# Local attention of a four-block kernel: one projection for queries and keys, the rotation's halves exchanged by VectorE, projections in two PSUM banks in turn

## The chip, the cores and the metric

The kernel runs on one core of one Trainium2 chip. The metric is the device time of one execution in microseconds (us). A core has five engines that run their own instruction queues in order and meet only at semaphores: PE (TensorE, matmuls), DVE (VectorE), ACT (ScalarE), POOL (GpSimd) and SP (SyncE, which issues DMAs here). PE reads SBUF and writes PSUM, which has 8 banks of 128 x 512 fp32. DVE and ACT read PSUM.

## What is computed

The reference is a model of four blocks, each with a layernorm and two branches. The change touches one branch of the first block only, two layers of local attention with a gated MLP behind it. Cut to what matters:

```
def _layer(x, wqkv, qs, ksc, wo, lg, lb, w1, b1, w2, b2):
    h = shift_token(x)
    q, k, v = split(h @ wqkv, 3)                 # 8 heads of 64
    q = l2norm(q) * qs
    k = l2norm(k) * ksc
    q, k = rotary_xpos(q, k)
    o = local_attention(q, k, v)                 # windows of 64 tokens, each sees itself and the one before
    x = x + o @ wo
    h = layernorm(shift_token(x)) * lg + lb
    a, g = split(h @ w1 + b1, 2)
    return x + (a * gelu(g)) @ w2 + b2

def rotate_half(x):
    x1, x2 = split(x, 2)
    return concatenate([-x2, x1])

def rotary_xpos(q, k):
    q = q * cos * scale + rotate_half(q) * sin * scale
    k = k * cos / scale + rotate_half(k) * sin / scale
```

Everything here is fp32. rotate_half pairs element i of a head with element i + 32 (64 elements a head).

## The kernel before

The kernel is one hand-ordered program: each phase is a function with one block per engine, and every wait on a semaphore is written out. There is no scheduler. The change is in `window_phase`, which works on transposed data: the 128 partitions of a tile are channels (for queries and keys two heads of 64), the 512 columns are tokens.

**Units and slots.** The phase has 16 units of 512 tokens (2 layers x 4 sequences x 2 halves). Each unit has 4 slots of 128 tokens, so attention runs in slots x = 0 to 63. All engines walk the same loop over x from -4 on, with r = x % 4. While slot x does attention for its unit, the engines also prepare the next unit (`prep_of`: queries, keys, values) and run the MLP of an earlier one (`hidden_of`, `centre_of`). The first preparation, x = -4 to -1, has no attention beside it; the last unit has no preparation beside it.

**Preparing queries and keys.** A unit needs 8 pairs n (4 for keys, 4 for queries). For each pair PE makes two projections in `pair` (L863 and L866): `wqk` into bank 4, and `wsw`, the same weights with the two halves of each head exchanged, into bank 5. ACT squares bank 4 (`square`, L1094, into `wa_sq`), from which PE sums norms (`square_sums`, L875). DVE in `rotate` multiplies bank 4 by scale and cosine table (L1244) and bank 5 by the exchanged scale and the signed sine table (L1247). POOL adds the two products (`add`, L1399) into `wa_kt` or `wa_qt`. `take` on PE makes a projection wait until the readers of the bank's last content are done: bank 4 for `wq_sq` and the first rotation product of the pair before, bank 5 for the second product of the pair before.

**Where the pairs stand.** Slots with r = 0, 1 and 2 hold pairs 0 to 2, 3 to 5 and 6 to 7; r = 3 has none, it projects values (L883) and spreads the norms (L889, L897).

**The attention of slot x.** PE: mask and scores (L912, L917) into banks 0 and 1, once the exponentials of slot x-1 have left them. DVE: maximum (L1256, then L1258). ACT: 8 exponentials (`exps`, L1108). DVE: reciprocal of the sums (L1265). POOL: division (L1409). In the next slot PE turns the probabilities in two halves (`turn`, L927), ACT copies each (`turned`, L1100), and PE applies the values (L940). ACT copies that out (`outputs`, L1117), and a slot later PE projects it (L950).

**ACT's order within a slot.** For r = 0 and 1: turned, square, turned, square, exps, outputs, (for r = 0 the first gelu, L1148), square, (the other two gelus). For r = 2: turned, square, exps, turned, square, outputs.

**MLP on PE.** In r = 0 `hidden` makes three chunks of two projections (L985, L986). The first chunk uses banks 6 and 7, the second banks 2 and 3, the third banks 6 and 7 again, so it waits for the first gelu (ACT) and `gated` (DVE, L1316) of chunk 0. The second waits for `outputs` of the slot before, which reads bank 3.

Of the kernel before, what the change touches and what calls it, by code (L numbers as in the profile page):

```python
# [31 lines left out]
class Core:  # L32
# [14 lines left out]
    def sb(self, ctx, name, shape, dt=F32):  # L47
        return ctx.enter_context(self.nc.sbuf_tensor(name, shape, dt))
# [691 lines left out]
def window_phase(c):  # L740
# [14 lines left out]
    HID_BANKS = [(6, 7), (2, 3), (6, 7)]

# [18 lines left out]
    with ExitStack() as ctx:  # L775
        sb = lambda n, shape, dt=F32: c.sb(ctx, f"wa_{n}", shape, dt)
        wqk = sb("wqk", [P, 2, 2, BLK])
        wsw = sb("wsw", [P, 2, 2, BLK])
        wv = sb("wv", [P, 2, BLK])
        wo = sb("wo", [P, 2, NPAIR, P])  # L780
        w1 = sb("w1", [P, 2, 2 * HID])
        w2 = sb("w2", [P, 2, 3, P])
        qks = sb("qks", [P, 2, 4])
        lnc = sb("lnc", [P, 2, 3])
        b1 = sb("b1", [P, 2, 3, 2])
        tab = sb("tab", [P, 4, T])
# [28 lines left out]

        @block.sync
        def _(sp):
            for dst, src in ((wqk[:, 0], d["wa_wqk"][0]), (wsw[:, 0], d["wa_wsw"][0]), (qks[:, 0], d["wa_qks"][0]),
                             (tab[:, :, 0:BLK], d["c_tab"][:, :, 0:BLK]), (gather[:, :, :], d["c_wgather"]),
                             (root[:, 0:2, :], d["c_wband"]), (qks[:, 1], d["wa_qks"][1])):  # L820
                sp.dma_start(dst, src).then_inc(s["wa_first"], 16)
            for dst, src in ((wv[:, 0], d["wa_wv"][0]), (spread[:, :, :], d["c_wspread"]),
                             (wo[:, 0], d["wa_wo"][0]), (rowsel[:, :, :], d["c_wrow"]), (tab[:, :, BLK:T], d["c_tab"][:, :, BLK:T]),
                             (w1[:, 0], d["wa_w1"][0]), (w2[:, 0], d["wa_w2"][0]), (lnc[:, 0], d["wa_lnc"][0]), (b1[:, 0], d["wa_b1"][0]),
                             (lnc[:, 1], d["wa_lnc"][1]), (b1[:, 1], d["wa_b1"][1]),
                             (wqk[:, 1], d["wa_wqk"][1]), (wsw[:, 1], d["wa_wsw"][1]), (wv[:, 1], d["wa_wv"][1]),
                             (wo[:, 1], d["wa_wo"][1]), (w1[:, 1], d["wa_w1"][1]), (w2[:, 1], d["wa_w2"][1])):
                sp.dma_start(dst, src).then_inc(s["wa_w"], 16)
            sp.wait_ge(s["wa_set"], 6)
            low = [0, 0]  # L830
            for w in range(UNITS):

                k = w % 2
                sp.wait_ge(s["wv_c"], 4 * w + 4)
                if w >= 2:
                    sp.wait_ge(s["wb_o"], 4 * (w - 1))
                sp.dma_start(vlow[64:P, k, :, :], v[0:64, k, :, :]).then_inc(s[f"wv_low{k}"], 16)
                sp.dma_start(vlow[0:64, k, 1:4, :], v[64:P, k, 0:3, :]).then_inc(s[f"wv_low{k}"], 16)
                if k:
                    sp.dma_start(vlow[0:64, 1, 0, :], v[64:P, 0, 3, :]).then_inc(s["wv_low1"], 16)  # L840
            sp.wait_ge(s["wv_low0"], 32 * UNITS // 2)
            sp.wait_ge(s["wv_low1"], 48 * UNITS // 2)

        @block.tensor
        def _(pe):
# [22 lines left out]

            def square_sums(w, n):
# [337 lines left out]
        def _(dve):  # L1207
# [1941 lines left out]
def more_constants(np):  # L3149
    f = np.float32  # L3150
    o = {}
# [65 lines left out]
    return o  # L3217


def halves_swapped(np, w):  # L3220

    w = w.reshape(w.shape[:-1] + (w.shape[-1] // 64, 2, 32))
    return w[..., ::-1, :].reshape(w.shape[:-3] + (-1,))


def more_layout(np, x):
    o = {}
    w = x["L0_ffn_wqkv"]
# [12 lines left out]
    b1[:, :, :HID] = x["L0_ffn_b1"].reshape(2, 2, HID)
# [127 lines left out]
```

## Time and profile before

| | us |
|---|---|
| runs of the kernel | 4858.39, 4867.31, 4883.55 (median 4867.31) |
| the profiled execution | 4858.6 |
| its span | 4856.8 |
| the phase that is changed | about 967 to 1930 of the span |
| one unit of it in steady state | 55.2 |

| engine | busy, us | share of the span |
|---|---|---|
| PE | 3788.2 | 78% |
| DVE | 2674.0 | 55% |
| ACT | 1944.9 | 40% |
| POOL | 759.1 | 16% |

The page gives busy time by engine, the TensorE clock that was granted in 40 slices (in tenths of full speed), and groups of instructions by line. The trace behind it gives single instructions with start, duration and the idle time before them with its releaser. 1.00 in the clock column of a stretch is TensorE's level of 2.4 GHz and 0.50 is 1.2 GHz. The ends of matmuls are modelled and overlap the next start, so for PE starts are read, not ends. One fp32 projection of 128 x 512 has two records (two passes).

### The profile page before, as it was taken

How to read it: one execution, taken by the hardware profiler on the slowest of the kernel's cores; microseconds unless marked ns; L12 is line 12 of the kernel's file. 1: busy time of each engine (PE TensorE's matmuls, PEld its weight loads, DVE VectorE, ACT ScalarE, POOL GpSimd, SP SyncE). 2: the span in 40 equal slices, each digit the busy share in tenths (PEclk: the TensorE clock that was granted, in tenths of full speed). 3: DMA queues.
4: the chain of work that ended last, by engine and by line, in shares of the span. 5: the costliest groups of instructions: out<-in, count | busy, mean ns of one | idle time of the engine just before them, and what ended most of it. 6: DMA issues, size and time to landing. Idle time of an engine off the chain costs nothing. (4 is left out here: it accounts for less than half of the span.)

```text
span 4856.8 us, 60006 instructions
## 1 busy us (share of the span) xinstructions
PE 3788.2 (78%) x21565; PEld 1654.5 (34%) x21565; DVE 2674.0 (55%) x5833; ACT 1944.9 (40%) x4050; POOL 759.1 (16%) x836
## 2 busy tenths in 40 slices
PE   4699999789999996799948989967745206676677
PEld 1122222145555553344312323324512103333334
DVE  4687788345555552444422323336775686676674
ACT  0376677646666664222206655523310001121120
POOL 1123232233333441000011121210000000000000
PEclk6799999989999998899969999979956557687788
DMA  2323222020100000000032232420000000000000
GB/s 60 55 75 73 57 74 48 22 68 18 25 18 18 18 18 14 30 1 0 0 49 34 44 63 33 58 38 1 0 5 3 21 0 1 0 1 1 1 0 18
DMA packets 79061, 129.14 MB, mean 27 GB/s; under 512 B 23106, under 2 KB 36970, under 8 KB 76610
## 3 DMA queue, kind: packets, MB, share of 16 engines
q1 hardware_dynamic: 64706, 103.74, 9.5%
q0 software_dynamic: 14080, 21.80, 3.3%
q8 instruction: 164, 2.69, 0.2%
q14 instruction: 111, 0.91, 0.1%
HBM read 92.30 MB, written 16.78 MB: 22 GB/s over the span
## 5 line engine op out<-in xcount | busy, mean ns | idle before, releaser
L679 DVE TENSOR_REDUCE fa_mx<-ps 128x2 f32<-128x1024 f32 x512 | 600.6, 1218 | 158.5 <-PE ps L554 156.1
L649 ACT ACTIVATE fa_pt<-ps 128x512 f32<-128x512 f32 x1024 | 534.0, 604 | 188.0 <-PE ps L575 185.6
L1888 ACT ACTIVATE gq_pt<-ps 128x512 f32<-128x512 f32 (+2 forms) x752 | 365.6, 579 | 353.4 <-PE ps L1828 351.8
L575 PE MATMUL ps<-fa_q,fa_k 75*128 75x512 bf16 x1024 | 314.8, 390 | 21.7 <-DMA fa_q<-fa_mp 16.3
L584 PE MATMUL ps<-fa_pt,fa_vt 128*9 128x512 f32 x2048 | 271.4, 602 | 0.5 <-ACT fa_otb L638 0.4
L2904 POOL TENSOR_TENSOR ls_mzb<-ls_mtb,ls_diag 128x512 f32<-128x512 f32 x8 | 10.1, 1261 | 1549.4 <-DVE ls_mtb L3033 1549.4
L1828 PE MATMUL ps<-gq_q,gq_k 72*128 72x512 bf16 (+2 forms) x752 | 229.1, 379 | 0.0
L1108 ACT ACTIVATE wa_sm<-ps,wa_nmx,wa_qsc 128x128 f32<-128x128 f32 x512 | 226.2, 466 | 0.4
L2143 ACT ACTIVATE moe_b_ga<-ps 128x512 f32<-128x512 f32 x144 | 86.0, 597 | 342.1 <-PE ps L2089 342.0
L554 PE MATMUL ps<-fa_km,fa_qm 64*128 64x512 bf16 x1024 | 173.2, 405 | 56.2 <-DVE fa_mx L679 28.9
L575 PEld LDWEIGHTS ps<-fa_q,fa_k 75*128 75x128 bf16 x1024 | 79.0, 97 | 352.5 <-ACT fa_pt L649 240.9
L1843 PE MATMUL ps<-gq_pt,gq_vb 128*9 128x512 f32 (+2 forms) x1504 | 196.7, 590 | 0.0
L1827 PE MATMUL ps<-gq_far,gq_eye 128*128 128x384 bf16 (+2 forms) x304 | 111.0, 367 | 108.5 <-DMA gq_k<-ga_scratch 108.5
L2829 PE MATMUL ps<-ls_vb,ls_mtb 32*32 32x128 f32 x352 | 21.5, 415 | 220.5 <-DVE ls_mtb L3028 220.5
L2225 DVE TENSOR_TENSOR moe_b_ga<-moe_b_ga,ps 128x512 f32<-128x512 f32 x128 | 88.0, 687 | 189.3 <-PE ps L2104 129.6
L2873 ACT ACTIVATE me_ga<-ps 128x512 f32<-128x512 f32 x128 | 75.6, 597 | 252.1 <-PE ps L2753 252.0
L1244 DVE SCALAR_TENSOR_TENSOR wa_rot<-ps,wa_qks,wa_tab 128x512 f32<-128x512 f32 x128 | 96.0, 750 | 132.5 <-ACT wa_sq L1094 132.5
L2769 PE MATMUL ps<-me_hsb,me_w 128*128 128x512 f32 x256 | 153.6, 684 | 10.2 <-DVE me_hsb L2975 9.6
L863 PE MATMUL ps<-wa_h,wa_wqk 128*128 128x512 f32 x256 | 136.9, 616 | 29.8 <-DVE wa_h L1224 18.0
L1409 POOL TENSOR_TENSOR wa_sm<-wa_sm,wa_rtot 128x1024 f32<-128x1024 f32 x64 | 121.4, 1896 | 245.5 <-DVE wa_rtot L1265 245.5
L2088 PE MATMUL ps<-moe_b_h,moe_b_w 128*128 128x512 f32 x288 | 154.2, 617 | 5.9 <-DVE moe_b_hs L2227 5.9
L1100 ACT ACTIVATE wa_pt<-ps 128x512 f32<-128x512 f32 x128 | 76.9, 601 | 187.3 <-PE ps L927 187.3
(445 smaller groups left out, 7498.2 us busy)
## 6 DMA issues: line engine op xcount, KB each, us to landing
gq_q<-ga_scratch POOLq DMA_DIRECT2D x48, 256.0 KB, 18.9
fa_q<-fa_scratch SPq DMA_DIRECT2D x144, 64.0 KB
fa_k<-fa_scratch SPq DMA_DIRECT2D x144, 64.0 KB
fa_qm<-fa_scratch SPq DMA_DIRECT2D x256, 32.0 KB
fa_km<-fa_scratch SPq DMA_DIRECT2D x256, 32.0 KB
fa_rs<-fa_ratio POOLq DMA_DIRECT2D x128, 64.0 KB, 2.5
wa_vlow<-wa_v SPq DMA_DIRECT2D x16, 512.0 KB, 4.4
fa_scratch<-fa_qp SPq DMA_DIRECT2D x24, 256.0 KB, 2.8
```

The costliest lines, as they stand in the source:

```text
L554: last = nc.tensor.matmul(out(j), qm[half, G % 2, two, t * P:(t + 1) * P], km[half, G % 2, two, i * BLK:(i + 1) * BLK], start=True, stop=True,
L575: nc.tensor.matmul(ps[:, 4 + n % 3, :], k[0:KROWS, h, t * P:(t + 1) * P], q[0:KROWS, h, i * BLK:(i + 1) * BLK], start=True, stop=True).the ...
L584: last = nc.tensor.matmul(ps[32 * j:32 * j + 9, 7, :], v[:, G // NG0 % 2, t, GRP * (G % NG0) + j, :], pt[:, rr % 2, j, :], start=(t == 0), ...
L649: nc.scalar.activation(pt[:, rr % 2, j, :], ps[:, 4 + n % 3, :], ACT.Exp, scale=scale).then_inc(s["fa_exp"], 1)
L679: nc.vector.tensor_reduce(mx[:, G % 2, t, 2 * two:2 * two + 2, i], pair(at), AX, ALU.max, negate=True).then_inc(s["fa_dve"], 1)
L863: nc.tensor.matmul(ps[:, 4, :], wqk[:, w // 8, x, p * P:(p + 1) * P], here, start=True, stop=True).then_inc(s["wq_pr"], 1)
L1108: ins = nc.scalar.activation(sm[:, x % 2, e, :], ps[:, e // 4, e % 4 * P:(e % 4 + 1) * P], ACT.Exp, scale=qsc[:, x // 4 % 2, x % 4, e:e + ...
L1828: nc.tensor.matmul(out, k6[0:72, u % 2, j, k0:k0 + nk], q6[0:72, u % 2, GQ * j:GQ * (j + 1), q0:q0 + nq], start=not masked, stop=True).the ...
L1843: last = nc.tensor.matmul(ps[32 * j:32 * j + 9, 4 + no % 2, 0:4 * nq], v[0:nk, u % 3, k, j, :], pt[0:nk, R % 2, j, 0:4 * nq], start=bool(f ...
L1888: nc.scalar.activation(pt[0:nk, R % 2, j, 0:4 * nq], ps[0:nk, n % 4, 0:4 * nq], ACT.Exp, scale=float(8) ** -0.5).then_inc(s["gq_exp"], 1)
L2088: nc.tensor.matmul(ps[:, 2 + n % 2, :], w1[:, e, f], h[:, it % 2, :], start=True, stop=True)
L2769: nc.tensor.matmul(ps[:, 7, :], w2[:, n // 2, n % 2, :], hs[:, n % 2, :], start=(n == 0), stop=(n == 2 * NE - 1)).then_inc(s["me_out"], 1)
```

## The change

The rows of each head are laid out so that the partner of every row stands 16 rows away in the same group of 32 (`pairs_near`, applied to weights, scales and tables on the host). Then one projection suffices: `rotate` multiplies the bank by the sine table into a new tile `sins`, by the cosine table into `rot`, and a stream_shuffle of VectorE exchanges the rows 16 apart of `sins` into the second half of `rot`. The sine table has its signs set for the place before the exchange. `wsw` and its two DMAs go, `qks` has half the columns, and the projections go to banks 4 and 5 in turn. The bank is given back after the square and both products of the pair two before. The shuffle reads SBUF and doesn't hold a bank. POOL's add waits, as before, for both halves of `rot`, thus for the shuffle. Cut to its core:

```diff
-    LOADS, FIRST = 17, 7
+    LOADS, FIRST = 16, 6
...
-        wsw = sb("wsw", [P, 2, 2, BLK])
...
+        sins = sb("sins", [P, 2, BLK])
...
-            for dst, src in ((wqk[:, 0], d["wa_wqk"][0]), (wsw[:, 0], d["wa_wsw"][0]), (qks[:, 0], d["wa_qks"][0]),
+            for dst, src in ((wqk[:, 0], d["wa_wqk"][0]), (qks[:, 0], d["wa_qks"][0]),
...
-                take(4, ("wq_sq", N + 1), ("wq_rot", 2 * N + 1))
-                nc.tensor.matmul(ps[:, 4, :], wqk[:, w // 8, x, p * P:(p + 1) * P], here, start=True, stop=True
-                                 ).then_inc(s["wq_pr"], 1)
-                take(5, ("wq_rot", 2 * N + 2))
-                nc.tensor.matmul(ps[:, 5, :], wsw[:, w // 8, x, p * P:(p + 1) * P], here, start=True, stop=True
+                bank = 4 + n % 2
+                take(bank, ("wq_sq", N + 1), ("wq_sin", N + 1), ("wq_rot", 2 * N + 1))
+                nc.tensor.matmul(ps[:, bank, :], wqk[:, w // 8, x, p * P:(p + 1) * P], here, start=True, stop=True
                                  ).then_inc(s["wq_pr"], 1)
...
-                act.wait_ge(s["wq_pr"], 2 * (8 * w + n) + 1)
+                act.wait_ge(s["wq_pr"], 8 * w + n + 1)
...
                 dve.wait_ge(s["wq_sq"], N + 1)
-                nc.vector.scalar_tensor_tensor(rot[:, N % 2, 0, :], ps[:, 4, :], qks[:, w // 8, 2 * x:2 * x + 1],
-                                               tab[:, 2 * x, half], ALU.mult, ALU.mult).then_inc(s["wq_rot"], 1)
-                dve.wait_ge(s["wq_pr"], 2 * N + 2)
-                nc.vector.scalar_tensor_tensor(rot[:, N % 2, 1, :], ps[:, 5, :], qks[:, w // 8, 2 * x + 1:2 * x + 2],
-                                               tab[:, 2 * x + 1, half], ALU.mult, ALU.mult).then_inc(s["wq_rot"], 1)
+                bank, scale = ps[:, 4 + n % 2, :], qks[:, w // 8, x:x + 1]
+                nc.vector.scalar_tensor_tensor(sins[:, N % 2, :], bank, scale, tab[:, 2 * x + 1, half], ALU.mult, ALU.mult
+                                               ).then_inc(s["wq_sin"], 1)
+                nc.vector.scalar_tensor_tensor(rot[:, N % 2, 0, :], bank, scale, tab[:, 2 * x, half], ALU.mult, ALU.mult
+                                               ).then_inc(s["wq_rot"], 1)
+
+                dve.wait_ge(s["wq_sin"], N + 1)
+                nc.vector.stream_shuffle(rot[:, N % 2, 1, :], sins[:, N % 2, :], [i ^ 16 for i in range(32)]).then_inc(s["wq_rot"], 1)
...
+def pairs_near(np, w):
+
+    w = w.reshape(w.shape[:-1] + (w.shape[-1] // 64, 2, 2, 16))
+    return w.swapaxes(-2, -3).reshape(w.shape[:-4] + (-1,))
```

PE's queue at the start of a slot with r = 0, before (ps is a PSUM bank, wa_h the tokens, wa_sm the probabilities to be turned, wa_xc the MLP's input; the brackets name the semaphores waited for):

```order
L927 MATMUL ps<-ident,wa_sm 128x128 [waits wb_tc,wb_p]
L927 MATMUL ps<-ident,wa_sm 128x128 x3
L863 MATMUL ps<-wa_h,wa_wqk 128x512 [waits wq_kn]
L866 MATMUL ps<-wa_h,wa_wsw 128x512 [waits wq_kn]
L927 MATMUL ps<-ident,wa_sm 128x128 [waits wb_tc,wb_p]
L927 MATMUL ps<-ident,wa_sm 128x128 x3
L863 MATMUL ps<-wa_h,wa_wqk 128x512 [waits wq_rot,wq_sq]
L866 MATMUL ps<-wa_h,wa_wsw 128x512 [waits wq_rot]
L940 MATMUL ps<-wa_pt,wa_vlow 64x64 [waits wb_oc,wb_tc]
```

The same place on PE after the change (`pair` is L864 there, `turn` L925, the values L938):

```order
L925 MATMUL ps<-ident,wa_sm 128x128 [waits wb_tc,wb_p]
L925 MATMUL ps<-ident,wa_sm 128x128 x3
L864 MATMUL ps<-wa_h,wa_wqk 128x512 [waits wq_kn]
L925 MATMUL ps<-ident,wa_sm 128x128 [waits wb_tc,wb_p]
L925 MATMUL ps<-ident,wa_sm 128x128 x3
L864 MATMUL ps<-wa_h,wa_wqk 128x512 [waits wq_kn]
L938 MATMUL ps<-wa_pt,wa_vlow 64x64 [waits wb_oc,wb_tc]
```

One projection stands ahead of the second turn where two stood, and the second pair's projection waits for the keys of the last unit (`wq_kn`, bank 5) and no longer for the first pair's rotation.

DVE's queue around the end of a slot with r = 1 and the start of r = 2, before (wa_rtot is the reciprocal of the sums, wa_mx and wa_nmx the maximum):

```order
L1244 SCALAR_TENSOR_TENSOR wa_rot<-ps,wa_qks,wa_tab 128x512 [waits wq_sq,wq_add]
L1247 SCALAR_TENSOR_TENSOR wa_rot<-ps,wa_qks,wa_tab 128x512 [waits wq_pr]
L1256 TENSOR_REDUCE wa_mx<-ps 128x8 [waits wb_ex,wb_s]
L1258 TENSOR_TENSOR wa_nmx<-wa_mx,wa_qsc 128x8 [waits wa_dve]
L1273 TENSOR_TENSOR xnt<-xnt,ps 128x128 [waits wb_y]
```

The same place on DVE after:

```order
L1243 SCALAR_TENSOR_TENSOR wa_sins<-ps,wa_qks,wa_tab 128x512 [waits wq_sq,wq_add]
L1245 SCALAR_TENSOR_TENSOR wa_rot<-ps,wa_qks,wa_tab 128x512
L1249 STREAM_SHUFFLE wa_rot<-wa_sins 128x512 [waits wq_sin]
L1257 TENSOR_REDUCE wa_mx<-ps 128x8 [waits wb_ex,wb_s]
L1259 TENSOR_TENSOR wa_nmx<-wa_mx,wa_qsc 128x8 [waits wa_dve]
L1274 TENSOR_TENSOR xnt<-xnt,ps 128x128 [waits wb_y]
```

Each rotation has a third instruction, the shuffle, and the maximum of the next slot is queued behind it.

## Rows read from the trace of the kernel before

**Rows 1.** Stretches: from:to, length, busy PE, PEld, DVE, ACT, POOL, clock, DMA, GB/s.
```profile
1400.00:1500.00 100.00, 95.52 (x940) 53.99 (x938) 52.73 (x87) 65.45 (x175) 34.54 (x26) 1.00 0.10 21
```

**Rows 2.** Timeline of PE, one unit: start, duration, instruction, [idle before, releaser].
```profile
1443.32 0.59 PE L912 MATMUL ps<-wa_band,wa_identb 128*128 128x512 bf16 x2 [0.63 <-ACT wa_sm L1108]
...
1448.02 0.60 PE L927 MATMUL ps<-ident,wa_sm 128*128 128x128 f32 x4
1448.96 1.10 PE L863 MATMUL ps<-wa_h,wa_wqk 128*128 128x512 f32 x2 [0.34 <-DVE wa_rot L1244]
...
1457.53 1.09 PE L985 MATMUL ps<-wa_xc,wa_w 128*85 128x512 f32 x2 [0.19 <-DVE wa_hg L1316]
...
1459.32 0.59 PE L912 MATMUL ps<-wa_band,wa_identb 128*128 128x512 bf16 x2
...
1463.19 1.02 PE L863 MATMUL ps<-wa_h,wa_wqk 128*128 128x512 f32 x2
1464.06 1.02 PE L866 MATMUL ps<-wa_h,wa_wsw 128*128 128x512 f32 x2
...
1474.03 0.60 PE L912 MATMUL ps<-wa_band,wa_identb 128*128 128x512 bf16 x2
...
1482.74 0.34 PE L940 MATMUL ps<-wa_pt,wa_vlow 128*64 128x64 f32 x4 [0.75 <-ACT wa_pt L1100]
...
1485.24 0.61 PE L912 MATMUL ps<-wa_band,wa_identb 128*128 128x512 bf16 x2
...
1498.52 0.59 PE L912 MATMUL ps<-wa_band,wa_identb 128*128 128x512 bf16 x2 [0.63 <-ACT wa_sm L1108]
```

**Rows 3.** Timeline of ACT, the same unit.
```profile
1450.59 0.45 ACT L1108 ACTIVATE wa_sm<-ps,wa_nmx,wa_qsc 128x128 f32<-128x128 f32 x1
...
1468.89 0.46 ACT L1108 ACTIVATE wa_sm<-ps,wa_nmx,wa_qsc 128x128 f32<-128x128 f32 x1
...
1471.95 0.48 ACT L1108 ACTIVATE wa_sm<-ps,wa_nmx,wa_qsc 128x128 f32<-128x128 f32 x1
...
1478.58 0.45 ACT L1108 ACTIVATE wa_sm<-ps,wa_nmx,wa_qsc 128x128 f32<-128x128 f32 x1
...
1497.81 0.48 ACT L1108 ACTIVATE wa_sm<-ps,wa_nmx,wa_qsc 128x128 f32<-128x128 f32 x1
```

**Rows 4.** Timeline of DVE, end of slot r = 1, start of r = 2.
```profile
1473.61 0.75 DVE L1244 SCALAR_TENSOR_TENSOR wa_rot<-ps,wa_qks,wa_tab 128x512 f32<-128x512 f32 x1 [0.24 <-ACT wa_sq L1094]
1474.28 0.74 DVE L1247 SCALAR_TENSOR_TENSOR wa_rot<-ps,wa_qks,wa_tab 128x512 f32<-128x512 f32 x1
1475.73 1.22 DVE L1256 TENSOR_REDUCE wa_mx<-ps 128x8 f32<-128x1024 f32 x1 [0.71 <-PE ps L917]
1476.99 0.17 DVE L1258 TENSOR_TENSOR wa_nmx<-wa_mx,wa_qsc 128x8 f32<-128x8 f32 x1
```

**Rows 5.** Shuffles of a later phase by tile (ns min/median/max); a fp32 TENSOR_TENSOR over 512.
```profile
L3015 DVE STREAM_SHUFFLE ls_row<-ls_fb x372: 266/310/318, 3813.0 to 4741.2; 128x132 f32<-128x132 f32 x124, 128x99 f32<-128x99 f32 x62
...
L3030 DVE STREAM_SHUFFLE ls_row<-ls_fb x12: 160/166/166, 3856.0 to 4743.1; 128x4 f32<-128x4 f32 x8, 128x3 f32<-128x3 f32 x4
...
3600.74 0.69 DVE L2408 TENSOR_TENSOR ql_tmp<-ql_tmp,ql_qb 128x512 f32<-128x512 f32 x1
```

**Rows 6.** Stretches around idle PE in this phase, columns as in rows 1.
```profile
1021.80:1023.90 2.10, 0.00 (x0) 0.01 (x1) 0.10 (x1) 2.10 (x11) 0.00 (x0) 1.00 0.00 0
1023.90:1027.90 4.00, 3.98 (x54) 2.83 (x55) 2.91 (x5) 0.36 (x1) 3.12 (x2) 0.60 0.00 0
...
1058.90:1065.40 6.50, 6.10 (x53) 4.67 (x50) 4.38 (x7) 1.25 (x5) 3.34 (x2) 0.50 0.26 61
...
1840.00:1845.00 5.00, 3.23 (x8) 1.21 (x8) 1.70 (x3) 3.67 (x7) 1.90 (x1) 1.00 0.00 0
```

**Rows 7.** Timeline of PE in the first preparation, pairs 6 and 7.
```profile
997.19 1.10 PE L863 MATMUL ps<-wa_h,wa_wqk 128*128 128x512 f32 x2 [0.42 <-DVE wa_rot L1244]
...
999.92 1.10 PE L863 MATMUL ps<-wa_h,wa_wqk 128*128 128x512 f32 x2 [0.42 <-DVE wa_rot L1244]
```

More of the change, by code:

```diff
@@ L745, in window_phase @@
     NT = 4 * UNITS
-    s = c.signals(wa_w=1, wa_first=1, wa_set=1, wq_h=1, wq_pr=1, wq_sq=1, wq_rot=1, wq_add=1, wq_sum=1, wq_root=1, wq_inv=1, wq_qt=1, wq_qs=1,
+    s = c.signals(wa_w=1, wa_first=1, wa_set=1, wq_h=1, wq_pr=1, wq_sq=1, wq_sin=1, wq_rot=1, wq_add=1, wq_sum=1, wq_root=1, wq_inv=1, wq_qt=1, wq_qs=1,
                   wq_sp=1, wq_kn=1, wq_pre=1, wv_ps=1, wv_c=1, wv_low0=1, wv_low1=1,
@@ L782, in window_phase @@
         w2 = sb("w2", [P, 2, 3, P])
-        qks = sb("qks", [P, 2, 4])
+        qks = sb("qks", [P, 2, 2])
         lnc = sb("lnc", [P, 2, 3])
@@ L825, in _ @@
                              (lnc[:, 1], d["wa_lnc"][1]), (b1[:, 1], d["wa_b1"][1]),
-                             (wqk[:, 1], d["wa_wqk"][1]), (wsw[:, 1], d["wa_wsw"][1]), (wv[:, 1], d["wa_wv"][1]),
+                             (wqk[:, 1], d["wa_wqk"][1]), (wv[:, 1], d["wa_wv"][1]),
                              (wo[:, 1], d["wa_wo"][1]), (w1[:, 1], d["wa_w1"][1]), (w2[:, 1], d["wa_w2"][1])):
@@ L1090, in square @@
             def square(w, n):
-                act.wait_ge(s["wq_pr"], 2 * (8 * w + n) + 1)
+                act.wait_ge(s["wq_pr"], 8 * w + n + 1)
                 if 8 * w + n >= 4:
                     act.wait_ge(s["wq_sum"], 8 * w + n - 3)
-                nc.scalar.activation(sq[:, n % 4, :], ps[:, 4, :], ACT.Square).then_inc(s["wq_sq"], 1)
+                nc.scalar.activation(sq[:, n % 4, :], ps[:, 4 + n % 2, :], ACT.Square).then_inc(s["wq_sq"], 1)
             def turned(x, j):
@@ L3179, in more_constants @@
     for sc in (scale, 1 / scale):
-        tabs.append(np.concatenate([cos * sc] * 4, 1).T)
-        tabs.append(np.concatenate([-sin * sc, sin * sc] * 2, 1).T)
+        tabs.append(pairs_near(np, np.concatenate([cos * sc] * 4, 1)).T)
+        tabs.append(pairs_near(np, np.concatenate([sin * sc, -sin * sc] * 2, 1)).T)
     o["c_tab"] = np.stack(tabs, 1).astype(f)
@@ L3217, in more_constants @@
     return o
-def halves_swapped(np, w):
-    w = w.reshape(w.shape[:-1] + (w.shape[-1] // 64, 2, 32))
-    return w[..., ::-1, :].reshape(w.shape[:-3] + (-1,))
 def more_layout(np, x):
@@ L3229, in more_layout @@
     qk = w[:, :, 0:1024].reshape(2, P, 2, 512)
-    o["wa_wqk"], o["wa_wsw"], o["wa_wv"] = qk, halves_swapped(np, qk), w[:, :, 1024:]
+    o["wa_wqk"], o["wa_wv"] = pairs_near(np, qk), w[:, :, 1024:]
     o["wa_wo"] = x["L0_ffn_wo"].reshape(2, 4, P, P).transpose(0, 2, 1, 3)
@@ L3236, in more_layout @@
     qs, ks = x["L0_ffn_q_scale"], x["L0_ffn_k_scale"]
-    four = np.stack([qs, halves_swapped(np, qs), ks, halves_swapped(np, ks)], 2)
-    o["wa_qks"] = np.concatenate([four, four], 1)
+    both = np.stack([pairs_near(np, qs), pairs_near(np, ks)], 2)
+    o["wa_qks"] = np.concatenate([both, both], 1)
     o["wa_lnc"] = np.stack([x["L0_ffn_ln_g"], x["L0_ffn_ln_b"], x["L0_ffn_b2"]], 2)
```

## The prediction

> **What bounds the kernel now.** I read the table of the page first, then stretches, then the timeline of one unit on PE, ACT and DVE. The change touches one phase of some 960 us of 4857. There PE is busy 95.5 of 100 us at a granted clock of 1.00 (2.4 GHz), ACT 65, DVE 53 [rows 1]. So PE looks like the bound, but a busy PE is only half of it: the timeline shows how long each slot is and what it waits for. In one unit L912 opens slot 0 at 1443.32, slot 1 at 1459.32, slot 2 at 1474.03, slot 3 at 1485.24 and the next unit at 1498.52: slots of 16.00, 14.71, 11.21 and 13.28, in all 55.20 us [rows 2]. Two slots end on a chain through ACT: the next unit's L912 waits for the last exponential, and the values L940 of slot 2 wait for ACT's copy, which is queued behind the exponentials [rows 2].
>
> **What goes from PE.** L866 starts 0.87 after L863 [rows 2], a projection costs 0.86 to 0.87, and 128 of them go. 128 x 0.86 = 110 us is the upper bound of the gain. I work it out slot by slot, since each has its own last wait.
>
> Slot 0. The second pair's L863 starts at 1448.96, held by the bank that DVE still reads. Without the L866 ahead of it the turn L927 starts at 1448.02 - 0.86 = 1447.16, takes 0.43 of issue, and the projection, now in the other bank, starts at 1447.59: 1.37 earlier. The square and the exponentials (first at 1450.59) follow by as much [rows 3]. From the exponentials the chain runs over the first gelu and its gated product to the third MLP chunk, L985 at 1457.53, which had to wait for DVE already [rows 2]. The two chunks and L912 follow. So slot 0 gains 1.37 and not 3 x 0.86. PE has two more idle spells of about 1 us here, one before the second chunk (bank 3 waits for ACT's outputs) and one before the third.
>
> Slot 1. On PE alone 14.71 - 3 x 0.86 = 12.13 us. But the exponentials, which start 9.57 after L912 (1468.89 - 1459.32), come only one L866 earlier, at 8.71; the eight starts take 3.06 (1468.89 to 1471.95), and L912 can start 0.71 after the last of them (1497.81 to 1498.52) [rows 2, 3]. That gives 12.48, later than PE's own: slot 1 gains 2.23.
>
> Slot 2. ACT does the copy of the first turn, the square of pair 6, the exponentials (1478.58), then the second copy, on which L940 at 1482.74 waits, 0.75 already [rows 2, 3]. No L866 stands ahead of any of these. Both L866 that go only lengthen that wait, to 2.5 us. Gain 0.
>
> Slot 3 has no pair. Gain 0.
>
> A unit thus gains 3.6 us. In 13 units the MLP runs along: 13 x 3.6 = 46.8. In the first two it doesn't, so slot 1 is ended by the exponentials before and after and gains only the 0.86 of one L866: 2 x 2.2 = 4.4. The last unit has no pairs.
>
> **What comes to DVE.** The two products start 0.67 apart [rows 4] and stay. The shuffle is new. Bounds: 0.31 for 132 columns is a floor; the slope from 4 to 132 columns, (310 - 166) / 128 = 1.13 ns, gives 0.74 for 512; an fp32 product over 512 in SBUF takes 0.69 [rows 5]. I take 0.71, nearest to the row with the same size, and 0.04 to the next start. As nothing shows a shuffle of 512, 1.22 us, the maximum over 1024 [rows 4], is my upper end. The load of its selection is in none of my terms: it lies beside the product ahead. The Trainium skill, VectorE: DVE Perf Modes, section on the perf-mode tier table, has some 2400 ns for a shuffle of 2048 elements and one element a cycle; an estimate from that page is 0.80 us for 512, and the sum below would be 1 us smaller. No run here shows that size.
>
> A rotation goes from 1.34 to 2.05 us of DVE, 128 times: 91 us more in an engine that is half idle. What is queued behind it? In slots 0 and 1 the reciprocal of the sums, which waits for the exponentials anyway. At the end of slot 1 the last rotation starts at 1473.61, 14.29 after L912, and 0.86 less after the change: 13.43. It ends at 15.48, that is 3.00 after the new start of slot 2. Then the maximum and the product behind it, 1.43 (1475.73 to 1477.16) [rows 4]: done at 4.43. The exponentials of slot 2 start at 4.55 (1478.58 - 1474.03). The shuffle is covered by 0.1 us. In slot 3 the inputs of the variance come 0.2 later with 0.3 to spare. POOL's add waits for the shuffle, but its results are read slots later.
>
> **First preparation.** Eight pairs run with nothing beside them, 2.73 apart (997.19 to 999.92), held by the single bank 4 [rows 7]. With two banks DVE sets the pace, 2.08. 8 x 0.65 = 5.2 us. Two loads of 512 KB less on SP's queue, one of them ahead of the start: between 0 and 1.5 us, taken as 0.
>
> **Sum at a clock that stays up**: 46.8 + 4.4 + 5.2 = 56.4 us.
>
> **What the clock takes back.** PE stood still for 2.10 us in this very phase, and in the 4.00 us that followed the granted clock was 0.60: 1.2 GHz for 3.2 of them, which costs PE 1.6 us of work [rows 6]. Elsewhere it was 0.50 for 6.50 us, worth 3.2. With two idle spells of under 1 us within five, PE busy 3.23 of 5.00, it stayed at 1.00 [rows 6]. The new spell in slot 2 (2.5 us, with small matmuls around it) is like the first case, those in slot 0 like the last. The work behind slot 2's spell (values, mean, scores, values' projections) is PE's own chain up to the exponentials of slot 3, so its delay isn't hidden. 15 units x 1.6 = 24 us. The Trainium skill, TensorE: Matmul & The Clock Gate, section on the failure mode of PSUM-queue cycling, says that a PE that idles briefly between groups of matmuls loses throughput to the clock going down and up. By that rule the time is this forecast and not the rival with a steady clock; the trace agrees where it shows 0.60 behind 2.10 us.
>
> 56.4 - 24 = 32.4 us. From the profiled execution: 4858.6 - 32.4 = 4826. The median of the three runs lies 8.7 above that execution, the lowest at it; a median of the changed kernel may lie as far off, so I add about half: **4830 us**.
>
> **The rivals.** (1) The clock holds: slot 2's spell doesn't bring it down, and the 56.4 us stand: 4802, with the same half 4806. For it: it was 1.00 throughout the steady phase [rows 1]. Against: no spell of over 1.1 us is in those units. (2) PE is the bound throughout, and all 110 us come: 4752. Against: the waits for ACT in slots 2 and 3. (3) The shuffle is dear or waits for more than its own input: at 1.22 us, 0.5 more each, slot 2's exponentials slip 0.4 and the inputs of the variance 0.5, about 1 us a unit, and the first preparation gives back 4: 19 us, so 4849, no change that can be told. (4) Slower than before: the clock goes down behind the spells of slot 0 too, or stays down as long as in the second case, 6.50 us a unit: 15 x 6.5 = 98 us back against 56 gained, with the same half 4904. It decides from 3.8 us lost in a unit; at 1.6 it doesn't. Against: dense work follows each spell, and with such work the clock came back after 3.2. (5) The change doesn't do what it says, for instance PE finds its banks held by the rotation two pairs back: with 2.05 us a rotation and at most three of them in 12 us a bank is free in time, so this has no weight of its own.
>
> **How the numbers follow.** 4830 (4814 to 4846) 50%; rival 1 22%; rival 2 3%; rival 3 15%; rival 4 10%. The range reaches from the low side of rival 1, 4795, over rival 3 to 4862 and leaves out rival 2, most of rival 4 and the tails. A measurement of this kernel can tell about 0.5%, 24 us, from no change, so faster means under 4843. Faster: 0.85 of the forecast, rivals 1 and 2: 0.67. Within: the rest of the forecast and rival 3: 0.23. Slower: 0.10.
>
> **What would show each step.** L912's distances in a steady unit: 14.6, 12.5, 11.2 and 13.3, the third and fourth longer by 1.6 together where the clock was down. L938 of slot 2 waits 2.5 us for ACT's copy. The clock column has 0.85 to 0.95 over the phase in place of 1.00. The shuffle lasts 0.69 to 0.74. The first pairs are 2.1 apart. The forecast is wrong if PE is busy 95% still, if the clock column stays at 1.00, or if the maximum of slot 2 ends later than 4.6 us after its L912.

## The result, and the profile after

The changed kernel takes 4808.34 us, median of 3 runs (4800.53 to 4809.84), against 4867.31: ratio 0.9884, 95% interval 0.9852 to 0.9917. It is faster, by 59 us where 37 were forecast. The profiled execution took 4800.53 us with a span of 4798.7.

From the page, the busy times and the row of the clock in 40 slices:

```profile
PE 3688.6 (77%) x21281; PEld 1603.9 (33%) x21309; DVE 2752.4 (57%) x6089; ACT 1942.6 (40%) x4050; POOL 760.0 (16%) x836
...
PEclk6799999989999998999969999979956556776788
```

Stretches of the phase, columns as in rows 1: all steady units (2 to 14), the stretch shown of before, and one place where the clock falls.

```profile
1095.99:1778.99 683.00, 607.20 (x6305) 349.79 (x6306) 446.87 (x826) 467.45 (x1275) 274.77 (x200) 0.99 0.09 20
...
1182.00:1185.20 3.20, 1.25 (x33) 1.18 (x34) 1.42 (x4) 2.44 (x11) 1.26 (x1) 0.99 0.00 0
1185.20:1188.60 3.40, 3.40 (x16) 0.68 (x19) 2.03 (x5) 1.18 (x2) 1.98 (x2) 0.51 0.00 0
```

```profile
1400.00:1500.00 100.00, 88.31 (x912) 51.32 (x912) 65.69 (x123) 70.25 (x195) 38.43 (x29) 1.00 0.10 21
```

Against rows 1, PE falls from 95.5 to 88.3 busy, DVE rises from 52.7 to 65.7: PE waits more although the phase is shorter. The granted clock falls in places (0.51 for 3.40 us behind a spell in which PE was busy 1.25 of 3.20), but over all steady units it is 0.99 in the mean.

Timeline of PE, one unit of after, answering to rows 2. L910 is the L912 of before, L864 the only projection, L938 the values:

```profile
1410.29 0.59 PE L910 MATMUL ps<-wa_band,wa_identb 128*128 128x512 bf16 x2 [0.62 <-ACT wa_sm L1106]
...
1414.68 1.02 PE L864 MATMUL ps<-wa_h,wa_wqk 128*128 128x512 f32 x2
...
1423.18 1.09 PE L983 MATMUL ps<-wa_xc,wa_w 128*85 128x512 f32 x2 [0.78 <-DVE wa_hg L1317]
...
1424.96 0.60 PE L910 MATMUL ps<-wa_band,wa_identb 128*128 128x512 bf16 x2
...
1437.39 0.59 PE L910 MATMUL ps<-wa_band,wa_identb 128*128 128x512 bf16 x2 [0.30 <-ACT wa_sm L1106]
...
1446.09 0.34 PE L938 MATMUL ps<-wa_pt,wa_vlow 128*64 128x64 f32 x4 [2.53 <-ACT wa_pt L1098]
...
1448.59 0.60 PE L910 MATMUL ps<-wa_band,wa_identb 128*128 128x512 bf16 x2
```

Slots 0 to 2 are 14.67, 12.43 and 11.20 us; the second projection has no wait left, slot 1 now ends on the exponentials, and the values of slot 2 wait 2.53 (0.75 in rows 2). ACT and DVE around slot 2, answering to rows 3 and 4; first ACT, then DVE:

```profile
1433.62 0.46 ACT L1106 ACTIVATE wa_sm<-ps,wa_nmx,wa_qsc 128x128 f32<-128x128 f32 x1
...
1441.93 0.45 ACT L1106 ACTIVATE wa_sm<-ps,wa_nmx,wa_qsc 128x128 f32<-128x128 f32 x1
...
1445.41 0.63 ACT L1098 ACTIVATE wa_pt<-ps 128x512 f32<-128x512 f32 x1
```

```profile
1438.32 0.75 DVE L1243 SCALAR_TENSOR_TENSOR wa_sins<-ps,wa_qks,wa_tab 128x512 f32<-128x512 f32 x1 [0.22 <-ACT wa_sq L1092]
1438.99 0.74 DVE L1245 SCALAR_TENSOR_TENSOR wa_rot<-ps,wa_qks,wa_tab 128x512 f32<-128x512 f32 x1
1439.65 0.01 DVE L1249 LOAD_MASK_SELECT wa_rot<-wa_sins  x1
1439.65 0.73 DVE L1249 STREAM_SHUFFLE wa_rot<-wa_sins 128x512 f32<-128x512 f32 x1
1440.28 1.22 DVE L1257 TENSOR_REDUCE wa_mx<-ps 128x8 f32<-128x1024 f32 x1
1441.53 0.23 DVE L1259 TENSOR_TENSOR wa_nmx<-wa_mx,wa_qsc 128x8 f32<-128x8 f32 x1
```

The maximum's product ends 4.37 after the slot's start (1441.76), the exponentials start at 4.54: the shuffle is covered. Of the 0.17 between them some 0.04 is the way from DVE to ACT (where the exponentials do wait for this product, in shuffle_twice below, they start 0.04 behind it), so 0.13 is to spare. All shuffles by line (ns, minimum, median, maximum):

```profile
L1249 DVE LOAD_MASK_SELECT wa_rot<-wa_sins x128: 2/13/27, 980.1 to 1765.1; - x128
L1249 DVE STREAM_SHUFFLE wa_rot<-wa_sins x128: 714/723/748, 980.1 to 1765.1; 128x512 f32<-128x512 f32 x128
```

First preparation, timeline of PE, answering to rows 7: 1.93 from pair to pair, 2.73 before.

```profile
988.10 1.10 PE L864 MATMUL ps<-wa_h,wa_wqk 128*128 128x512 f32 x2 [0.48 <-DVE wa_rot L1245]
990.03 1.10 PE L864 MATMUL ps<-wa_h,wa_wqk 128*128 128x512 f32 x2 [0.48 <-DVE wa_rot L1245]
```

**Where the time went.** A whole run is a coarse measure here. I call "the phase" what lies from the start of its first projection to the start of the MLP's last output product, and "the rest" the run's time less that. Before: phase 943.3, rest 3915.3. Of before there is one traced execution. After, in three profiled executions (the second and third were taken for the experiments below): phase 892.8, 896.5 and 899.4, rest 3907.8, 3925.5 and 3921.7. So the rest, whose code is the same but for two loads fewer, moves by 18 us from execution to execution; the runs below have up to 3933.0 in it. The phase gained 50.5, 46.8 and 43.9 against the one trace of before. In the first set of runs the rest happened to help. The experiments are therefore read from the slots and the phase first.

### The profile page after: what moved, and what is told of

Same layout as the page of the kernel before. It is cut to its first block and busy times, and to the rows that moved or that the text cites. A ratio compares the mean times of both kernels' runs of the same rounds, so it can differ in the third digit from the quotient of the medians.

```text
span 4798.7 us, 59722 instructions
## 1 busy us (share of the span) xinstructions
PE 3688.6 (77%) x21281; PEld 1603.9 (33%) x21309; DVE 2752.4 (57%) x6089; ACT 1942.6 (40%) x4050; POOL 760.0 (16%) x836
## 5 line engine op out<-in xcount | busy, mean ns | idle before, releaser
L2089 PE MATMUL ps<-moe_b_h,moe_b_w 128*128 128x512 f32 x288 | 154.2, 617 | 5.9 <-DVE moe_b_hs L2228 5.9
L1997 DVE TENSOR_SCALAR gq_otb<-ps 128x384 f32<-128x384 f32 (+2 forms) x76 | 45.9, 606 | 188.7 <-PE ps L1844 185.7
L864 PE MATMUL ps<-wa_h,wa_wqk 128*128 128x512 f32 x256 | 134.4, 609 | 24.8 <-DVE wa_h L1222 17.9
L2754 PE MATMUL ps<-me_hb,me_w 128*128 128x512 f32 x256 | 151.7, 685 | 0.0
L2090 PE MATMUL ps<-moe_b_h,moe_b_w 128*128 128x512 f32 x288 | 148.0, 596 | 0.0
```

The costliest lines, as they stand in the source:

```text
L2089: nc.tensor.matmul(ps[:, 2 + n % 2, :], w1[:, e, f], h[:, it % 2, :], start=True, stop=True)
L2754: nc.tensor.matmul(ps[:, 3 + n % 2, :], w1[:, n // 2, n % 2 * P:n % 2 * P + P], h[:, :], start=True, stop=True).then_inc(s["me_h_ps"], 1)
```

## The experiments

The distances between the starts of two slots (L910, the mask ahead of the scores) are the same to 0.02 us in all units whose clock stays up, but for slot 0, which is 0.6 to 0.7 longer in every second unit; the table gives the shorter one. So slots are compared to 0.02 us. "Drops" are steady units (13 in a run) with the clock at 0.50 in slot 2 or 3. Each ratio is to runs of before from the same set, whose medians were 4867.3 for after, 4861.7 for after_again, fill_spell, one_bank and no_shuffle, 4860.1 for second_kept, shuffle_twice and the two exps_later runs, and 4863.6 for the others.

| run | slots 0 to 3 without a drop, us | drops | units 2 to 14, us | phase, us | whole run, median us | ratio to before, 95% interval |
|---|---|---|---|---|---|---|
| before | 16.00 14.71 11.21 13.28 | 0 | 721.8 | 943.3 | | |
| after | 14.67 12.43 11.20 13.28 | 6 | 683.0 | 892.8 | 4808.3 | 0.9884 (0.9852 to 0.9917) |
| after_again | 14.68 12.43 11.20 13.28 | 6 | 683.0 | 896.5 | 4812.0 | 0.9894 (0.9874 to 0.9914) |
| after_third | 14.68 12.43 11.20 13.28 | 7 | 684.5 | 899.4 | 4823.9 | 0.9919 (0.9897 to 0.9940) |
| fill_spell | 14.68 12.43 11.20 13.28 | 0 | 674.1 | 882.7 | 4802.7 | 0.9892 (0.9850 to 0.9935) |
| fill_one | 14.68 12.44 11.20 13.28 | 1 | 675.9 | 890.6 | 4814.2 | 0.9899 (0.9857 to 0.9941) |
| one_bank | 16.67 14.02 11.20 13.28 | 8 | 735.5 | 972.0 | 4893.8 | 1.0058 (1.0029 to 1.0086) |
| second_kept | 15.55 13.78 11.22 13.28 | 8 | 719.2 | 937.4 | 4855.3 | 0.9995 (0.9979 to 1.0010) |
| no_shuffle | 14.68 12.43 11.20 13.28 | 7 | 684.5 | 896.3 | 4820.4 | 0.9907 (0.9883 to 0.9932) |
| shuffle_twice | 14.68 12.80 11.69 13.73 | 10 | 703.7 | 921.3 | 4848.2 | 0.9986 (0.9967 to 1.0005) |
| exps_later | 14.69 12.44 10.01 14.76 | 0 | 678.1 | 890.2 | 4801.3 | 0.9879 (0.9858 to 0.9901) |
| exps_later_centre | 14.68 12.43 10.01 13.88 | 0 | 666.4 | 880.3 | 4795.1 | 0.9865 (0.9839 to 0.9891) |
| divide_first | 14.68 12.43 10.01 13.28 | 0 | 658.6 | 869.2 | 4783.9 | 0.9839 (0.9818 to 0.9860) |
| sums_behind | 14.68 12.43 9.25 13.48 | 0 | 651.4 | 855.0 | 4772.4 | 0.9806 (0.9774 to 0.9838) |

Whole runs of the changed kernel were thus 59, 50 and 40 us under before in three sets, and its phase 44 to 51.

### What brings the clock down, and when

**The changed kernel again**, no edit.

> The changed kernel once more. In its first trace 6 of the 13 steady units (2 to 14) show a drop of the granted clock to 0.50 behind slot 2's spell of 2.5 us, and are 1.5 us longer. Theory (where the spell lies in time decides, not the program): about as many drops, 4 to 9, but in other units; units without one at 51.57 and 52.17 us. Rival (the program or the place in it decides): the same units 3, 6, 9, 11, 12 and 13. Both give about 4808 us; in the phase 51 us less than before between its first projection and the start of unit 15 and on to its end.

The same six units (3, 6, 9, 11, 12, 13), to 0.03 us. By this run alone the rival holds, that the program decides. The third execution was meant to confirm it:

> The changed kernel a third time, beside the three above on one chip. Theory (the units are set by the program's own timing): the drops lie in units 3, 6, 9, 11, 12 and 13 again, and the steady units 2 to 14 take 683.0 us. Rival: one or more of them in another unit.

It did the opposite: units 2, 3, 5, 8, 11, 13 and 14. Units 2 to 14 in that run:

```profile
1115.54:1800.02 684.48, 608.59 (x6305) 350.49 (x6306) 446.97 (x826) 467.48 (x1275) 274.77 (x200) 0.98 0.09 20
```

So the program and the place in it don't decide alone, and I had called my own theory fallen too early. That it is where a spell lies in time which decides is my reading and not shown: two patterns of units came up, and no_shuffle below has the second one, unit for unit. A drop costs 1.3 to 1.5 us a unit.

**The spell filled.**

```
+ for _ in range(2 if n == 7 else 0):
+     nc.tensor.matmul(ps[:, bank, :], wqk[...], here, start=True, stop=True)
```

> The last projection of a preparation (pair 7, in slot 2) is made three times into its own bank: 2 x 0.87 = 1.74 us of PE work that nobody needs, put into slot 2's idle spell of 2.5 us. Theory (the spell is idle PE that waits for ACT's copy behind the exponentials, and it is what brings the clock down): the spell shrinks to 0.8, the slots stay 14.67, 12.43, 11.20 and 13.28, no unit shows a drop, and the phase is 9 us shorter than the changed kernel's (6 drops of 1.5): 4799 us. Rival 1 (PE work in slot 2 is on the path): 1.74 a unit more, 15 x 1.74 = 26 us, 4834 us. Rival 2 (the drops come from elsewhere): as many drops as before, 4808 us.

```profile
1104.61:1778.70 674.09, 620.50 (x6358) 356.82 (x6358) 447.22 (x826) 467.47 (x1275) 274.86 (x200) 1.00 0.09 20
```

The values of slot 2 now wait 0.81:

```profile
1400.09 0.34 PE L940 MATMUL ps<-wa_pt,wa_vlow 128*64 128x64 f32 x4 [0.81 <-ACT wa_pt L1100]
```

No drop in 13 units, and they are 8.9 us shorter although PE is busy for 13.3 us more. In the steady units the theory holds to 0.1 us; the whole phase is 10 to 17 us shorter, as its start and its end differ too. With the loop at 1 in place of 2:

> Like the run that made pair 7's projection three times, but twice: slot 2's idle spell becomes about 1.7 us. Slots stay at 14.67, 12.43, 11.20 and 13.28. Theory (the clock's drops come from the length of the spell and from where it lies, which lets 2.5 us drop it in 6 of 13 units and 0.8 us in none): fewer than 6 of the 13 steady units with a drop, the phase 0 to 9 us shorter than the changed kernel's, 4800 to 4808 us. Rival (any spell over 1.1 us is as bad): as many drops, perhaps in other units.

One drop in 13, behind spells of 1.68. So 2.53 us is no sure drop and 1.68 no sure hold. With slot 2's spell changed alone, the longer one brought more drops; but its length is not all that counts, as the runs below show. In one_bank, where PE idles some 1.8 in slots 0 and 2 of a unit and 1.35 in slot 1, there were eight; in exps_later, with 1.34 and 1.40 in a unit, none; in second_kept, with the same 2.54 as here and more work around it, eight.

### Is it the projection or the bank?

**One bank**: `bank = 4` for all pairs on PE, ACT and DVE.

> The changed kernel with all projections in bank 4, in place of banks 4 and 5 in turn. Theory (the two banks carry most of it): in one bank the next projection must wait for both products of the one before it, 3.40 us from start to start (before: 2.73, it waited for the first product alone). In slot 0 the second projection, which stands ahead of the exponentials, starts 6.39 instead of 4.39 after the slot's start: slot 0 16.67; in slot 1 the fifth starts at 7.28 instead of 5.68: slot 1 14.03; slots 2 and 3 stay. That is 3.6 a unit, all that the change won there, so 13 x 3.6 + 2 x 3 + 8 x 1.47 = 65 us over the changed kernel, 4873 us, less up to 9 where the drops of the clock go: no faster than before. Rival (my prediction's steps: the projection that goes brings the time, the bank only 0.34 in slot 0 and 5 us in the first preparation): 13 x 0.34 + 12 = 16 us over the changed kernel, 4825 us.

Timeline of PE, first pairs of slot 0 and the second of slot 1:

```profile
1531.41 1.10 PE L864 MATMUL ps<-wa_h,wa_wqk 128*128 128x512 f32 x2 [0.46 <-issue]
1534.80 1.10 PE L864 MATMUL ps<-wa_h,wa_wqk 128*128 128x512 f32 x2 [1.85 <-DVE wa_rot L1245]
...
1552.36 1.10 PE L864 MATMUL ps<-wa_h,wa_wqk 128*128 128x512 f32 x2 [1.35 <-DVE wa_rot L1245]
```

The slots came as the theory had them, 16.67 and 14.02 (forecast 16.67 and 14.03), 3.39 from start to start, and the kernel is slower than before. The phase is 73 to 79 us longer than the changed kernel's three, where 65 were forecast (the whole run took 4894 and not 4873): the eight drops cost 14 and not 9, and the first preparation lost 7 more, since there the pairs are 4.33 apart and not 3.40, with projections of twice the length (a granted clock of 0.59 and 0.50 from 1000 to 1010 and to 1020):

```profile
1007.40 2.04 PE L864 MATMUL ps<-wa_h,wa_wqk 128*128 128x512 f32 x2 [1.71 <-DVE wa_rot L1245]
1011.73 2.05 PE L864 MATMUL ps<-wa_h,wa_wqk 128*128 128x512 f32 x2 [1.71 <-DVE wa_rot L1245]
```

**Two banks, with much of the projection work back.**

```
+ for _ in range(1 if n in (1, 2, 4, 5) else 0):
+     nc.tensor.matmul(ps[:, bank, :], wqk[...], here, start=True, stop=True)
```

> The changed kernel with one projection of 0.87 us that nobody needs ahead of pairs 1, 2, 4 and 5, into the bank that the true one then writes: two banks, but a good part of the projections that went are back, at about the places in slots 0 and 1 where the second ones stood. Theory (slot by slot, by the last wait): slot 0: only the one ahead of the exponentials counts, the other falls into an idle spell of 0.88: 14.67 + 0.87 = 15.54; slot 1: the exponentials would come at 9.58, but PE's own work is longer, 12.13 + 1.74 = 13.87; slots 2 and 3 as they were. 2.3 us a unit, 13 x 2.3 + 2 x 1.5 = 33 us over the changed kernel, 4841 us. Rival 1 (all PE work counts): 4 x 0.87 = 3.5 a unit, 4858 us. Rival 2 (the banks alone carry the gain): within 5 us of the changed kernel.

Slots 15.55 and 13.78 (forecast 15.54 and 13.87): the slot rule holds, and a unit is 1.4 shorter than before where the change alone has 3.6. But the whole run took 4855 and not 4841, since the clock took more than in the changed kernel: eight units with a drop, two of which took 57.27 in place of 54.42, in all 16 us (without drops units 2 to 14 would take 7 x 53.83 + 6 x 54.41 = 703.3). With that the gain in whole runs is gone (ratio 0.9995), and the phase is 6 us shorter than before. So one projection in a single bank gives less than nothing, and two banks with four of the eight second projections back give nothing that a whole run shows. Two banks with all eight back were not tried. Why there are more drops here, behind the same spell of 2.54, is open.

### What the shuffle costs

**Without it**: the product with the sines goes straight to its half of `rot`, and the pairs are not exchanged.

> Leaves out the exchange of the pairs: the second product is written straight to where the shuffle put it, so a rotation takes 1.34 us of DVE again and no wait between them. Theory (the shuffle is covered in the steady units): slots stay within 0.1 of 14.67, 12.43, 11.20 and 13.28, only the first preparation gains, 1.93 to about 1.5 from pair to pair, 3 to 4 us: 4804 us. Rival (the shuffle is on the path of slot 2 and slot 3): the exponentials of slot 2 come 0.6 sooner, up to 1.2 a unit with slot 3, 4808 - 4 - 16 = 4788 us.

Slots to 0.01 as in the changed kernel: in the steady units the shuffle costs nothing. The length of the part ahead of them differs by 6 us between executions, but the distance of the pairs there can be read:

```profile
999.84 1.10 PE L864 MATMUL ps<-wa_h,wa_wqk 128*128 128x512 f32 x2 [0.19 <-DVE wa_rot L1245]
1001.59 1.10 PE L864 MATMUL ps<-wa_h,wa_wqk 128*128 128x512 f32 x2 [0.29 <-ACT wa_sq L1092]
1003.23 1.10 PE L864 MATMUL ps<-wa_h,wa_wqk 128*128 128x512 f32 x2 [0.19 <-DVE wa_rot L1245]
```

They are 1.64 and 1.75 apart where the changed kernel has 1.93, so the shuffle costs about 0.24 a pair, 2 us in all and not the 3 to 4 forecast: without it PE's idle time ahead of a pair ends in turn on ACT's square and on DVE's product.

**Twice**: a shuffle into a tile `more` ahead of each.

> Each shuffle is made twice, the first time into a tile that nobody reads: a rotation takes 0.62 us more of DVE, 2.55 in place of 1.93. Theory (one shuffle just fits into slot 2, a second doesn't): the maximum's product in slot 2 ends at 4.99 instead of 4.37, so the exponentials start at 5.06 instead of 4.54, slot 2 takes 11.7; the inputs of the variance come 0.6 later against slot 3, slot 3 takes 13.9; slots 0 and 1 stay at 14.67 and 12.43; first preparation 5 us more. 15 x 1.1 + 5 = 21 us over the changed kernel, 4831 us. Rival (DVE has room, it is busy 66 of 100): all slots within 0.1, only the 5 us of the first preparation, 4813 us.

DVE and ACT in slot 2, and PE at the start of slot 1, of a unit without a drop:

```profile
1459.73 1.16 PE L949 MATMUL ps<-wa_ot,wa_wo 128*128 128x128 f32 x8 [0.46 <-DVE wa_hg L1321]
...
1475.20 0.23 DVE L1263 TENSOR_TENSOR wa_nmx<-wa_mx,wa_qsc 128x8 f32<-128x8 f32 x1
...
1475.47 0.46 ACT L1107 ACTIVATE wa_sm<-ps,wa_nmx,wa_qsc 128x128 f32<-128x128 f32 x1 [0.39 <-DVE wa_nmx L1263]
```

The slot began at 1470.44, so the exponentials start at 5.03 (forecast 5.06) and wait for the maximum, 0.49 later than with one shuffle: the 0.62 less the 0.13 that were to spare. Slots 2 and 3 grew by 0.49 and 0.45, and slot 1 by 0.37, which I had missed: PE's output projection waits there for a bank whose last reader, the gated product, stands behind the rotation of slot 0. 0.62 us more of DVE a rotation cost 1.3 a unit, and slot 2's spell, now 3.03, came with drops in 10 units: 4848 us in place of the 4831 forecast. DVE is 72% busy in the steady units of that run: the busy share doesn't tell that there is no room left.

### Taking the new wait away

The spell of slot 2 comes from an order on ACT: the second copy (L1098, on which the values wait) stands behind eight exponentials.

```
  # ACT, r == 2
+ turned(x - 1, 1)
  exps(x)
- turned(x - 1, 1)
  square(w, 7)
```

> ACT's order in slot 2: the second copy of the turned weights ahead of the exponentials, in place of behind them. Theory: the values start right behind the squares' sums, at 6.1 after the slot's start in place of 8.70, the exponentials 0.9 later; slot 2 then ends on the square of pair 7, at 10.0 instead of 11.20. But DVE's centring stands behind the last rotation, so the inputs of the variance come late and slot 3 grows by 1.0 to 1.3: within 8 us of the changed kernel, 4800 to 4816. Rival (slot 3 has room): 1.2 a unit less, 18 us, and no drops: 4781 us.

Slot 2 is 10.01, as forecast. Slot 3 takes the gain back and more (14.76), and PE shows what for:

```profile
1458.69 0.43 PE L966 MATMUL ps<-wa_xsq,mean_w 128*32 128x128 f32 x8 [1.40 <-ACT wa_xsq L1153]
```

```
  # DVE, r == 2
  totals(x)
+ centre(u)
  rotate(w, 7)
- centre(u)
```

> The same order on ACT, and on DVE the centring ahead of the rotation of pair 7. Theory: slot 2 at 10.0, slot 3 stays at 13.28; PE's longest idle spell in a unit falls from 2.5 to 1.5 us, so most drops of the clock go: 15 x 1.2 + 0 to 9 = 18 to 27 us under the changed kernel, 4781 to 4790 us. Rival 1 (slot 3 gets the wait in another place, through the last rotation, which now ends 0.7 later, and the maximum behind it): no gain, 4808 us. Rival 2 (a spell of 1.5 us brings the clock down as often or oftener): 4790 to 4800 us.

Better, but slot 3 has 13.88 and not 13.28, and the run 4795 us where 4781 to 4790 were forecast. The turn of its first copy has a new releaser, POOL:

```profile
1456.01 0.66 PE L925 MATMUL ps<-ident,wa_sm 128*128 128x128 f32 x4 [0.43 <-POOL wa_sm L1410]
```

```
  # POOL, r == 2
  add(w, 6)
+ divide(x)
  add(w, 7)
- divide(x)
```

> The order with the exponentials behind the second copy and the centring ahead, and on POOL in slot 2 the division ahead of the last pair's addition. In the run without this, slot 3 grew to 13.88, with 0.43 of idle PE ahead of the first turn, which waited for POOL's division. Theory: that wait goes, slot 3 takes 13.45, a unit 50.57 or 51.15: 15 x 0.43 = 6 us under that run, 20 to 28 us under the changed kernel, about 4788 us. Rival (slot 3 is set by the chain from the maximum over the inverses, which the late rotation of pair 7 delays): slot 3 stays at 13.88, 4795 us.

Slot 3 is 13.28 again, 0.17 better than forecast. PE in slot 2 still waits 1.34 for the last square, which is no longer needed before slot 3. With `square_sums(w, 7)` moved from the end of slot 2 to behind the scores of slot 3:

> As the run with the division first, and the sums of pair 7's squares moved behind the scores of slot 3, ahead of the variance: slot 2 then ends on the exponentials, 8.53 + 0.71 = 9.24 after its start, not on the square behind them. Theory: slot 2 9.24, slot 3 13.45 + 0.36 of PE for the sums = 13.8 to 14.2, as its maximum already waits for DVE: a unit 0 to 0.4 shorter than with the division first, 0 to 6 us. Rival: DVE (the last rotation runs into slot 3) takes all of it back: slot 3 14.21, no difference.

```profile
1431.13 0.59 PE L910 MATMUL ps<-wa_band,wa_identb 128*128 128x512 bf16 x2 [0.30 <-ACT wa_sm L1106]
1440.39 0.59 PE L910 MATMUL ps<-wa_band,wa_identb 128*128 128x512 bf16 x2 [0.94 <-ACT wa_sm L1106]
...
1453.87 0.59 PE L910 MATMUL ps<-wa_band,wa_identb 128*128 128x512 bf16 x2 [0.25 <-ACT wa_sm L1106]
```

Slot 2 is 9.25, and slot 3, forecast at 13.8 to 14.2, has 13.48: 0.55 a unit less, 4772.4 us, 1.9% under before, and the phase is 38 to 44 us shorter than the changed kernel's.

## Why the prediction came out as it did

The direction and the places of the gain were right. The time was not so well met: 4808.3 lies 6 us under the 4814 to 4846 that belonged to the forecast itself, and inside the wide range from 4795 only because that reached down to rival 1. The forecast was 32.4 us for the phase, and it gained 47.1 in the mean of three executions; of the 59 us of the first set, some 7.5 (by the two profiled executions) are the rest of the program, and luck. Point by point:

| term | forecast, us | measured, us | from |
|---|---|---|---|
| slot 0, slot 1 a unit | 1.37, 2.23 | 1.33, 2.28 | slots of before and after |
| 13 steady units, clock up | 46.8 | 47.7 | 721.80 - 674.09 (fill_spell) |
| clock, 13 steady units | -20.8 | -8.9, -9.0, -10.4 | 683.00, 683.04, 684.48 - 674.09 |
| first preparation and units 0 and 1, with their clock | 9.6 - 3.2 = 6.4 | 10.3, 6.5, 4.7 | first projection to unit 2: 130.21 less 119.96, 123.70, 125.56 |
| last unit to the end | 0 | 1.5, 1.5, 1.9 | 91.28 less 89.79, 89.78, 89.40 |

**What failed is one term, "15 units x 1.6 = 24 us".** The price of a drop was right (1.5 against 1.6, its mechanism shown by fill_spell), but not that every spell brings one: I had one row of a fall behind 2.10 us and made a rule of it. Six or seven of 13 spells of 2.53 us did, and the steady units paid 8.9 to 10.4 us where the term has 20.8. One row can't say how often a drop comes, so the number should have stood between 0 and 15 drops, with the middle as the value: 12 us. The sign that I had named, a granted clock of 0.85 to 0.95, did not fit my own term: 3.2 us at half the clock in each unit of some 52 make 0.97. It was 0.99 and 0.98, less of a fall than either. Of the 14.7 us between the forecast and the mean of the three, this term is 11.4 in the steady units alone; the last unit, put at 0, is 1.6, and the steady units' slots and the start are 0.9 and 0.8. Rival 1 (the clock holds, 4806) named a time nearer to the run's 4808, but not for its reason: the clock did fall, and in that set the rest of the program was 7.5 us faster than in before.

**The rule of the Trainium skill** (TensorE: Matmul & The Clock Gate, the failure mode of PSUM-queue cycling) was right in kind: filling the spell ended the drops and won 8.9 us. Taken as "each unit pays" it was too dear by a factor of two here.

**The chains held.** Second projection without a wait, third hidden chunk held by DVE (0.78), slot 1 ended by the exponentials at 8.66 (forecast 8.71), slot 2 unchanged with 2.53 of idle PE (forecast 2.5), slot 3 unchanged. What I had weighed too lightly is the second bank. I gave it 0.34 in slot 0 and 5 us at the start, and gave rival 5, in which banks are held, no weight. That was right for the change as it is, but the run in one bank shows why: a rotation of two products from the same bank holds it for 3.39 us and not 2.73, and one bank would have turned the gain into a loss.

**The shuffle** took 0.723 us in 128 cases (I took 0.71; my estimate from the page VectorE: DVE Perf Modes of the Trainium skill had been 0.80), and the next start came 0.62 behind it, so a rotation takes 1.93 to 1.97 of DVE and not 2.05. It was covered by 0.13 in slot 2 (forecast 0.1), and shuffle_twice shows that rival 3 decided from there: with 0.62 us more the gain fell to 22 us in the phase and to what whole runs can't tell from none (ratio 0.9986, 0.9967 to 1.0005).

## What to carry to other kernels

When work leaves the busiest engine, compute each slot's new end from its last wait, not from the sum of what left: here 110 us of PE's work went and 48 us were won in the steady units, and one projection won nothing without the second bank. The time that remains shows up as one longer wait, and its releaser's queue (here a copy behind eight exponentials) is where the next gain lies; moving it opened a new wait on DVE, then on POOL, then on a square, and each had to be moved in turn. Price an idle spell on TensorE as a chance of a drop times its cost, and check by filling the spell with work that nobody needs.

## What the runs showed of the hardware

- Spells of idle PE of the same 2.53 us, with the same instructions around them, were followed by a granted clock of 0.50 in 6 of 13 units of one execution, in the same 6 of a second, and in 7 of a third, four of them other ones. With 3.03 us it was 10 of 13 (shuffle_twice), with 1.68 one (fill_one), with 0.81 none (fill_spell). With 1.34 and 1.40 in a unit it was none (exps_later), with some 1.8 in two slots of a unit eight (one_bank), and with 2.54 and more work in the slots before it eight (second_kept).
- A projection of 512 columns by two passes of fp32 lasts 1.02 to 1.10 at a granted clock of 1.00 and 2.05 at 0.50; in the first preparation of one_bank, with PE busy 6.35 and 5.94 of 10 us, the granted clock was 0.59 and 0.50, and a pair took 4.33 in place of 3.40.
- A shuffle of 128x512 fp32 lasts 0.72 us, the next instruction on DVE starts 0.62 after it, and the load of its selection (13 ns) is hidden.
